# Attention block on eight cores: a mean matmul moved inside a u chunk, its reading moved ahead of two v_lo, and the last read and store cut in two

## What was changed

Three things. In batch 0, step 0, the matmul of batch 1's group means is issued between the two halves (k = 0 and k = 1) of u chunk 2 and no longer ahead of that chunk; the order of the bank uses stays as it was. VectorE reads that mean right behind the row maxima of the first score tile, ahead of the two v_lo. At the end, the last 128x256 addition is two of 128x128, and the second half of its result is stored by ScalarE's queue while the first goes by the sync queue.

```diff
@@ sync @@
             for m in range(2):
                 for c in range(KC):
                     sp.wait_ge(tail_out, 2 * m + c + 1)
-                    sp.dma_start(of_pair(out_dram[B - 1, :, c, HALF:], m), of_pair(resid[:, 1, c, :], m)).then_inc(stored[1], 16)
+                    quads = slice(0, QUADS // 2) if (m, c) == (1, KC - 1) else slice(0, QUADS)
+                    sp.dma_start(of_pair(out_dram[B - 1, :, c, HALF:], m)[:, quads],
+                                 of_pair(resid[:, 1, c, :], m)[:, quads]).then_inc(stored[1], 16)
             sp.wait_ge(stored[0], B * 16)
-            sp.wait_ge(stored[1], (B - 1) * 16 + 2 * KC * 16)
+            sp.wait_ge(stored[1], (B - 1) * 16 + (2 * KC + 1) * 16)
@@ tensor @@
-            def u_chunk(b, c):
+            def u_chunk(b, c, between=None):
...
                     mm = pe.matmul(dst[:], at_lo[:, k, w], hi, start=False, stop=(k == KC - 1))
+                    if k == 0 and between is not None:
+                        group_mean(between)
                 mm.then_inc(u_mm, 1)
...
             def staged(b, s):
                 for kind, c in SLOTS[part_of(b, B)][s]:
-                    if kind == "u":
+                    if (b, s) == (0, 0):
+                        if kind == "u":
+                            u_chunk(0, c, between=1 if c == 2 else None)
+                    elif kind == "u":
                         u_chunk(b + is_ahead(kind, c), c)
@@ scalar @@
+            def store_last_half():
+                c, quads = KC - 1, slice(QUADS // 2, QUADS)
+                act.wait_ge(tail_out, 2 * KC + 1)
+                act.dma_start(of_pair(out_dram[B - 1, :, c, HALF:], 1)[:, quads],
+                              of_pair(resid[:, 1, c, :], 1)[:, quads]).then_inc(stored[1], 16)
...
             tail_high(1)
+            store_last_half()
@@ vector, finish_tail @@
-                made = stage[c][:, 0:HALF // 2] if m == 0 else sums[:, c, 0:HALF // 2]
-                dve.scalar_tensor_tensor(out=dst, in0=made.rearrange("p (i x) -> p i x", i=QUADS),
-                                         scalar=bv_sb[:, c:c + 1], in1=dst, op0=ALU.add, op1=ALU.add).then_inc(tail_out, 1)
+                made = (stage[c][:, 0:HALF // 2] if m == 0 else sums[:, c, 0:HALF // 2]).rearrange("p (i x) -> p i x", i=QUADS)
+                parts = 2 if (m, c) == (1, KC - 1) else 1
+                for part in range(parts):
+                    quads = slice(part * QUADS // parts, (part + 1) * QUADS // parts)
+                    dve.scalar_tensor_tensor(out=dst[:, quads], in0=made[:, quads], scalar=bv_sb[:, c:c + 1],
+                                             in1=dst[:, quads], op0=ALU.add, op1=ALU.add).then_inc(tail_out, 1)
@@ vector, first_batch @@
                 row_max(0, 0)
+                read_mean(1)
                 for c in range(2):
                     v_low(0, c)
-                read_mean(1)
                 u_add(0, 2)
```

## The program it belongs to

```python
def _gn(v, G=16, eps=1e-5):               # v is x, read as (32, 256, 32, 32)
    B_, H_, W_, C_ = v.shape
    g = v.reshape(B_, H_, W_, G, C_ // G)
    m = jnp.mean(g, axis=(1, 2, 4), keepdims=True)
    s = jnp.var(g, axis=(1, 2, 4), keepdims=True)
    return ((g - m) / jnp.sqrt(s + eps)).reshape(v.shape)

def _L0_conv_ref(x, Wq, bq, Wk, bk, Wv, bv, rel_h, rel_w):
    xf = x.reshape(b, c, n)               # n = 1024 positions, c = 256 channels
    q = jnp.einsum('oc,bcn->bon', Wq, xf) + bq[None, :, None]
    k = jnp.einsum('oc,bcn->bon', Wk, xf) + bk[None, :, None]
    v = jnp.einsum('oc,bcn->bon', Wv, xf) + bv[None, :, None]
    content_content = jnp.einsum('bci,bcj->bij', q, k)
    rel = (rel_h + rel_w).reshape(c, n)
    content_position = jnp.einsum('cp,bcj->bpj', rel, q)
    attention = jax.nn.softmax(content_content + content_position, axis=-1)
    out = jnp.einsum('bcj,bij->bci', v, attention)
    return out.reshape(b, c, w, h)

x = x + _L0_conv_ref(_gn(x), ...)
```

## Where the time went without the edit

| | |
|---|---|
| median of 3 runs | 246.06 us (245.86 to 246.14) |
| the profiled execution's own time | 245.78 us |
| its span, slowest core (core 6) | 244.0 us (all cores: 242.4 to 244.0) |
| granted TensorE clock | 1.000 on seven cores, 0.999 on one |
| PE busy | 237.2 us, 97% of the span, 1191 matmuls |
| DVE busy | 177.1 us, 73% |
| ACT busy | 136.8 us, 56% |
| POOL busy | 69.1 us, 28% |
| DMA moved | 29.38 MB |
| DMA in the span's slices of 6.1 us, GB/s, first to tenth | 158 283 210 9 172 0 125 196 84 194 |

### Profiler output for the unedited kernel

The page is one execution under the profiler, slowest core; times in us unless marked ns, Lnnn a source line. Parts: engine busy times, 40 slices in busy tenths (PEclk is TensorE's granted clock), DMA queues, the critical chain, the costliest instruction groups (busy, mean ns, idle before and its releaser), DMA issues.

```text
span 244.0 us, 3178 instructions; the slowest of 8 cores (242.4 to 244.0 us)
## 1 busy us (share of the span) xinstructions
PE 237.2 (97%) x1191; PEld 199.9 (82%) x1191; DVE 177.1 (73%) x279; ACT 136.8 (56%) x182; POOL 69.1 (28%) x61
## 2 busy tenths in 40 slices
PE   7999899989999999999999999999999999999995
PEld 5689688867888888888888888888888888888994
DVE  1799879787999667677998657777778655959611
ACT  2087649967465294566465295567555556575300
POOL 2031699304029960022028960022022000000000
PEclk9999999999999999999999999999999999999999
DMA  6970406847903707345642806355642828085041
GB/s 158 283 210 9 172 0 125 196 84 194 259 5 55 206 0 155 105 80 179 121 140 42 217 0 150 110 87 172 126 134 35 220 44 221 1 189 142 15 129 43
DMA packets 17076, 29.38 MB, mean 120 GB/s; under 512 B 4002, under 2 KB 4260, under 8 KB 17060
## 3 DMA queue, kind: packets, MB, share of 16 engines
q1 hardware_dynamic: 17056, 29.17, 47.7%
q10 hardware_dynamic: 4, 0.00, 0.0%
HBM read 9.24 MB, written 4.19 MB: 55 GB/s over the span
## 4 chain that ended last, share of the span: by engine, by line
PE 83%; DVE 8%; DMA 5%; SPq 1%; issue 1%; ACT 0%; ACTq 0%
PE scores L562 28%; PE sums L590 11%; PE sums L591 10%; PE sums L592 10%; DMA front<-in_x 3%; PE stage L529 2%; PE stage L531 2%; DMA pt_raw<-blocks 2%; PE stage L530 2%; PE scores L549 2%; PE stage L516 2%; PE stage L518 2%; PE stage L517 2%; DVE local L867 2%; PE scores L553 1%; SPq L298 1%
## 5 line engine op out<-in xcount | busy, mean ns | idle before, releaser
L762 ACT ACTIVATE probs<-scores,neg_max 128x1024 f32<-128x1024 f32 x32 | 35.6, 1114 | 36.9 <-DVE neg_max L1003 36.5
L998 DVE STREAM_TRANSPOSE blocks<-probs 128x1024 f32<-128x1024 f32 x30 | 37.2, 1240 | 14.9 <-ACT probs L769 14.9
L1003 DVE TENSOR_REDUCE neg_max<-scores 128x1 f32<-128x1024 f32 x32 | 38.8, 1213 | 11.8 <-PE scores L562 10.4
L590 PE MATMUL sums<-pt_hi,v_hi 128*128 128x512 f32 x112 | 44.3, 395 | 0.9 <-DVE pt_lo L987 0.9
L591 PE MATMUL sums<-pt_lo,v_hi 128*128 128x512 f32 x112 | 43.8, 391 | 0.0
L592 PE MATMUL sums<-pt_hi,v_lo 128*128 128x512 f32 x112 | 43.6, 390 | 0.0
L987 DVE TENSOR_TENSOR pt_lo<-pt_raw,pt_hi 128x1024 fp32r<-128x1024 f32 x28 | 34.8, 1245 | 11.5 <-ACT pt_hi L753 11.5
L1224 POOL TENSOR_TENSOR u_lo<-u_sum,u_hi 128x512 fp32r<-128x512 f32 x14 | 18.5, 1321 | 82.8 <-ACT u_hi L731 82.7
L769 ACT ACTIVATE probs<-probs,row_inv 128x1024 f32<-128x1024 f32 x31 | 35.7, 1152 | 8.8 <-DVE row_inv L1008 8.8
L753 ACT ACTIVATE pt_hi<-pt_raw 128x1024 fp32r<-128x1024 f32 x28 | 29.2, 1050 | 14.5 <-issue 9.7
L562 PE MATMUL scores<-z_hi,u_hi 128*128 128x512 f32 x112 | 34.7, 391 | 0.0
(11 more groups left out here) (147 smaller groups left out, 373.1 us busy)
## 6 DMA issues: line engine op xcount, KB each, us to landing
pt_raw<-blocks SPq DMA_DIRECT2D x60, 256.0 KB, 4.7
resid<-in_x SPq DMA_DIRECT2D x8, 512.0 KB, 5.2
out<-resid SPq DMA_DIRECT2D x7, 512.0 KB, 5.3
front<-in_x SPq DMA_DIRECT2D x4, 512.0 KB, 8.6
front<-in_x SPq DMA_DIRECT2D x2, 1024.0 KB, 6.6
out<-resid SPq DMA_DIRECT2D x4, 128.0 KB, 2.0
wq_sb<-in_L_conv_Wq SPq DMA_DIRECT2D x1, 256.0 KB, 6.7
wk_sb<-in_L_conv_Wk SPq DMA_DIRECT2D x1, 256.0 KB, 7.6
```

The lines of the kernel that those rows point to most:

```text
L590: pe.matmul(sums[:, c, :], v_hi[:, t, w], pt_hi[:, slot, j, :], start=(t == 0), stop=False)
L762: act.activation(probs[:, s % 2, :].rearrange("p (q t r) -> p q t r", q=QUADS, r=Q32) if by_move else probs[:, s % 2, :], scores[s % 2][:] ...
L998: dve.transpose(blocks[:, slot, :, :, at], probs[:, s % 2, :].rearrange("p (q t r) -> p q t r", q=QUADS, r=Q32)).then_inc(turned, 1)
L1003: dve.tensor_reduce(neg_max[:, s % 2:s % 2 + 1], scores[s % 2][:], AX.X, ALU.max, negate=True).then_inc(max_done, 1)
```

## Measured

New time over old: 0.9955, so close to no change.

The kernel now takes 244.58 us (median of 16 runs), where the kernel before took 245.81 us in the runs beside them; the ratio is 0.9955, 95% interval [0.9943, 0.9968]: 1.2 us faster, against 1.15 forecast. Fifteen of the 16 runs took 244.15 to 246.04 us; one took 277.1 us, with a granted clock of 0.82 to 0.90 on four cores, and is not in the ratio.

A forecast was written before the change was run, and what follows sets the result against it. TensorE, busy for 97% of the span, was taken to bound the kernel; 246.06 us less 1.0 us kept from the first batch and 0.15 us at the end gave about 244.9 us, range 244.3 to 245.8.

The forecast's parts named there:

- The wait for the mean's reading: First batch: next u chunk waits for its bank until VectorE reads the mean; reading it ahead of two v_lo saves 0.7 us.
- a slow first matmul: First batch, first matmul of the u chunk whose bank held the mean: 0.1 us saved once it finds the bank free.
- The wait for the statistics: First batch: mean matmul waits for the statistics after the first score tile; behind half the u chunk, 0.3 us goes.
- The size of the head: First batch, TensorE's standstills at the two places the change touches: 1.1 us gained in all.
- Does the gain last?: After 36 us TensorE waits once, 0.9 us for pt_lo; its moves come 1.1 us earlier too, so about 1.0 us is kept.
- the 0.1 held back: Between the 1.1 us gained in the first batch and the about 1.0 us the prediction kept to the end.
- strongest case for a slower kernel: pt_lo wait grows by the whole first-batch gain, second queue's last store lands 0.3 us later: 246.4 us; slower had chance 0.03.
- The tail: Last 128x256 reading and store in halves: some 0.1 us transfer saved plus overlap, less a second instruction; 0.15 us gained.

## Review

### Why the prediction was right, and where a term was off

**Main cause of the measured outcome.** The kernel went from 245.81 to 244.58 us because TensorE, which has work for 97% of the span, no longer stands still in the first batch between the first and the second score tile. From the start of the first tile's last four matmuls to the first matmul of the second tile it took 5.17 us (mean of 8 cores) and takes 3.97. Of these 1.20 us, 0.86 come from reading the mean ahead of the two v_lo, which frees its PSUM bank for the next u chunk; the other 0.34 come from the mean matmul's place inside the u chunk, and only together with the earlier reading. With these two moves and the end of the kernel left as it was, the kernel took 244.68 us against 245.91, and the stretch 3.98. With only the last addition and store halved it took 245.88. (Stretches and waits are of one profiled execution of each kernel, times medians of 6 to 25 runs.)

**The wait for the mean's reading.** The prediction said that a u chunk waits 0.7 us, plus 0.1 for a slow first matmul, because its PSUM bank holds the mean, which VectorE reads only behind two v_lo. Right: moving the reading alone cut the stretch by 0.86 us (to 4.31) and the time to 245.06 us. In the kernel before, the trace had the chunk's first weight load 0.99 us idle until the reading of the mean. Of that 0.03 us lies between two loads anyhow, and 0.23 is the lead with which a load ordinarily starts ahead of its matmul, so the price is taken from the spacing of the matmuls (27.56 less 26.60, less the usual 0.23, which is 0.73) and not from the idle time of the load. The prediction also said that the two v_lo, read later now, would still end before the second score tile overwrites what they read. They start 0.11 us later than before, counted from the first tile's last four matmuls, end at 28.07 us, and the second tile starts at 28.39 without a wait.

**The wait for the statistics.** The prediction put 0.3 us on the mean matmul standing ahead of the u chunk. Right in the sum, but only together with the first: with the matmul moved alone the stretch stayed at 5.17 us and the kernel at 245.84, and the idle time before the second u chunk's weight load grew from 0.99 to 1.44 us. The later wait absorbs whatever the earlier one gives up, since it ends by VectorE's order, which starts behind the first score tile and the statistics, and not by how far TensorE has come in the u chunk. The prediction added the two as if independent; it came out right because both were made.

**The size of the head.** 1.1 us was forecast from the rows and 1.20 measured. Start to start, the parts are: from the score tile's last four matmuls to the next instruction 1.23 us before and 0.91 after (0.32 gained, 0.3 forecast); the mean matmul to its successor 0.24 and 0.14 (0.10 gained, not forecast: behind a standstill it runs longer, 0.41 us against 0.31); the last matmul of one u chunk to the first of the next 0.96 and 0.23 (0.73, 0.7 forecast); and that first matmul to its successor 0.34 and 0.30 (0.04, where 0.1 was forecast). The term that was short is the mean matmul; the term that was long is the last, because the mean is read just in time for the matmul and a little late for its weight load, so that 0.07 us of slow start stays.

**Does the gain last?** The prediction kept 1.0 of 1.1 us, from fear that the one later wait (TensorE for pt_lo, at about 54 us, up to 0.9 us) would grow. It did not: over the 8 cores it was 0.31 us on the mean before and 0.26 after, and the body of the kernel (from the second score tile to the last matmul) 210.95 and 210.89 us. The moves of turned rows that it hangs on are issued after the same score tiles and came earlier with them: the first starts 13.45 to 13.47 us behind the first tile's last four matmuls before, on every core, and 12.24 to 12.27 after. So the 0.1 held back was the step too careful. The prediction's strongest case for a slower kernel (246.4 us) had this wait grow by the whole head gain, and the second store of the end land 0.3 us late; neither happened.

**The tail.** The prediction estimated that halving the last addition and store gains 0.15 us: 0.1 of transfer and some overlap, less a second instruction. About 0.2 is seen in the traces (3.44 to 3.23 us from the start of the last matmul to the end of the span; 3.16 with the tail edit alone; four kernels with the whole store lie at 3.31 to 3.45). The second half's store is issued 0.13 us later than the whole one was, since two half additions take 0.61 us and not 0.48, and 64 KB land in 1.7 us where 128 KB take 2.0. So the sign and the parts are as forecast, but landing gives 0.3 and not 0.1; how much of it is transfer and how much overlap no run separates. Part of the 0.2 is chance: the whole stores took 2.3 to 2.4 us on cores 2 and 3 before; on the four cores where they took 2.0 (0, 1, 6 and 7) the tail went from 3.31 to 3.16 us. In the device time it is not shown: with the tail edit alone the ratio was 0.9992 [0.998, 1.0004], and with the two moves at the head alone the time fell by as much as with all three (1.23 us). The Trainium skill, "DMA: Bandwidth & Descriptors", section "Anatomy of one DMA — SWDGE (gpsimd) path", gives a transfer of that path a constant of about 2 us and a part that goes with its bytes; from its figure of 436e3 bytes for each us, 64 KB less would be an estimated 0.15 us. The stores here go by the queues of the sync engine and of ScalarE, not by that path, so no run here tests its figures on their own ground. By that model halving a store leaves nearly all of its cost, and so it is in the trace (1.7 of 2.0 us left); the saving measured, 0.3 us, is larger than the estimate, and the measurement decides. The Trainium skill, "Trainium Kernel Development and Optimization", section "Key Constraints", says that DMAs issued from several engines share the same 16 DMA engines, so that a second issuer saves only issue time. The trace agrees as far as it goes: the sync engine's issue took 0.37 us from 240.00, and ScalarE's started at 240.26, before that was over.

**Sum.** 1.15 us forecast, 1.23 measured (the stretches of the profiled executions add up to 1.41 on the mean of the cores; the rest is not seen in the time); the predicted 244.9 us stands beside a measured 244.58, and 0.25 us of that distance is the kernel before itself, which read 246.06 us in the three runs the forecast started from and 245.81 in the runs beside the new kernel.

### What to carry to other kernels

When a small result shares alternating PSUM banks with big products, the engine that reads it frees the bank: put its reading first, ahead of reads that nobody waits for yet; here one moved line was worth 0.86 us of the stretch. Two waits in a row on the same engine don't add up when the later one ends by another engine's order: removing the earlier one is worth nothing until the later one is gone (0.00 us alone, 0.34 together here). Count a gain on the bounding engine from the spacing of its instructions, not from the idle time that a trace gives for a weight load, and compare stretches between two events on each core: the stretch changed here agrees within 0.04 us on the 8 cores of each execution, where their whole spans scatter by up to 2.1 us.

### What the runs showed of the hardware

- TensorE's first matmul behind a standstill is dearer: 0.50 us against 0.39 for the same 128x512 product, with the successor 0.34 us behind its start and not 0.23, and 0.41 against 0.31 for the mean matmul. A break costs about 0.1 us on top of the idle time, at a granted clock of 1.000. Where only the weight load was held up, and the matmul itself came in its turn, 0.07 us of that is left (0.47 us, successor at 0.30). Right behind the 128x32 mean matmul the product shows the same 0.47 and 0.31 with no wait at all; in both places its weight load starts only 0.03 to 0.04 us ahead of it, and not 0.23.
- The wait for the first pt_lo differs between cores of one execution, from 0 to 1.1 us, with the same program. It goes with how long the moves of turned rows take to land. Of the second group of four moves (issued some 18 to 22 us behind the start of the first score tile's last four matmuls), the slowest landed in 4.5 to 5.0 us on the cores without the wait and in 5.7 to 6.0 us where the wait was 0.9 us or more (the kernels before and after, with the head alone and with the tail alone, 32 cores in all). In the trace after, the slowest took 5.7 us on core 4, where the first pt_hi starts at 49.19 us, and 4.6 on core 6, where it starts at 48.49, though core 6 issued its moves 0.4 us later (the last of the four at 43.8 against 43.4). The wait is as large as the whole gain of this change. What makes a move land late on one core is left open; no run here tried to separate it.
